# A twelve-layer macaron kernel: matmuls that nobody reads, two between expert tiles and eight ahead of the first

**Trace summary.** One profiled execution on the slowest core, in us unless ns is written; L12 is line 12 of the kernel. 1 busy time (PEld: TensorE's weight loads), 2 busy tenths in 40 slices (PEclk: granted clock), 3 DMA queues, 4 the chain that ended last, 5 costly groups with the idle time before them and its releaser, 6 DMA issues. The chain is left out here.

```text
span 2027.7 us, 27696 instructions
## 1 busy us (share of the span) xinstructions
PE 1552.8 (77%) x9006; PEld 870.9 (43%) x9006; DVE 1111.3 (55%) x2467; ACT 916.0 (45%) x2099; POOL 349.9 (17%) x497
## 2 busy tenths in 40 slices
PE   4798474999999676585499999995575676999668
PEld 3466472455555465475122222223465442222245
DVE  5466522333333433412788888876412676788556
ACT  3343233444444223122288788782112234777523
POOL 0110261000000062364130100000464001000000
PEclk7696595999999787688699999996798787999969
DMA  2000444201200344344420303002344015221000
GB/s 66 5 1 1 138 124 112 63 32 32 63 1 1 101 121 123 101 131 128 123 74 1 73 1 74 1 1 69 98 131 118 16 47 141 67 57 31 1 0 21
DMA packets 96333, 126.07 MB, mean 62 GB/s; under 512 B 14772, under 2 KB 65972, under 8 KB 95692
## 3 DMA queue, kind: packets, MB, share of 16 engines
q1 hardware_dynamic: 86540, 105.26, 18.2%
q0 software_dynamic: 7936, 16.27, 2.9%
q10 hardware_dynamic: 1728, 2.88, 0.7%
HBM read 87.57 MB, written 36.80 MB: 61 GB/s over the span
## 5 line engine op out<-in xcount | busy, mean ns | idle before, releaser
L1926 DVE TENSOR_REDUCE MAXI<-psum 128x2 f32<-128x1024 f32 x384 | 457.5, 1220 | 92.3 <-PE psum L1734 89.5
L1843 ACT ACTIVATE EX<-psum 128x512 f32<-128x512 f32 x768 | 412.9, 605 | 105.3 <-PE psum L1755 105.1
L1755 PE MATMUL psum<-QM,KM 64*128 64x512 bf16 x768 | 227.6, 384 | 28.9 <-ACT EX L1843 21.7
L2191 PE MATMUL psum<-EX,N 128*128 128x512 f32 x512 | 238.2, 608 | 0.0
L2249 ACT ACTIVATE EX<-psum 128x512 f32<-128x512 f32 x256 | 149.3, 599 | 174.3 <-PE psum L2183 174.3
L1734 PE MATMUL psum<-KM,QS 64*128 64x512 bf16 x768 | 185.1, 402 | 37.9 <-DVE MAXI L1926 15.6
L1765 PE MATMUL psum<-EX,VST 128*32 128x512 f32 x1536 | 203.6, 606 | 1.0 <-ACT OT L1857 1.0
L1030 POOL DMA_INDIRECT m_XG<-rows,m_ROWS x124 | 121.8, 982 | 398.3 <-DVE m_ROWS L1245 361.7
L1075 PE MATMUL psum<-m_DOWN,m_H 128*128 x992 | 145.9, 294 | 57.6 <-issue 32.1
L1283 DVE TENSOR_SCALAR m_Y<-psum 128x128 f32<-128x128 f32 x124 | 36.0, 290 | 279.9 <-PE psum L1075 168.0
L1062 PE MATMUL psum<-m_XT,m_W 128*128 128x128 f32 x992 | 149.6, 299 | 16.9 <-DVE m_XT L1276 12.8
(11 more groups left out here) (300 smaller groups left out, 2175.4 us busy)
## 6 DMA issues: line engine op xcount, KB each, us to landing
m_W<-in_w_dram SPq DMA_DIRECT2D x124, 256.0 KB
parts<-PART SPq DMA_DIRECT2D x36, 256.0 KB, 2.3
m_DOWN<-in_w_dram SPq DMA_DIRECT2D x32, 256.0 KB, 4.8
parts<-PART SPq DMA_DIRECT2D x12, 384.0 KB, 2.5
parts<-PART SPq DMA_DIRECT2D x36, 128.0 KB, 2.1
rows<-N SPq DMA_DIRECT2D x16, 256.0 KB, 3.9
N<-y SPq DMA_DIRECT2D x16, 256.0 KB, 4.3
parts<-FIX SPq DMA_DIRECT2D x16, 256.0 KB, 3.0
```

Source lines behind the costliest of these rows:

```text
L1755: pe.matmul(bank_of(("score", n, i)), KM[r, buf, g, m, kt * P:(kt + 1) * P], QM[r, n % 2, MAPS[at] // slots, :], start=True, stop=True).th ...
L1843: act.activation(EX[:, n % 2, kt, MAPS[j], :], bank_of(("score", n, i)), ACT.Exp, scale=SM_SCALE).then_inc(S["exp"].sem, 1)
L1926: dve.tensor_reduce(MAXI[:, n % 2, qt, columns], pair(i), AX, ALU.max, negate=True).then_inc(S["reduced"].sem, 1)
L2191: last = pe.matmul(banks[4 + j], N[:, n // per_b * TB + kt, :], EX[:, n % 2, kt, j, :], start=kt == 0, stop=kt == TB - 1)
```

**Starting point.**

| | before |
|---|---|
| median of 3 runs | 2027.41 us (2021.47 to 2031.89) |
| profiled execution, its own time | 2029.48 us |
| its span | 2027.7 us |
| mean granted TensorE clock | 0.864 |
| TensorE busy | 1552.8 us (77%) |
| VectorE busy | 1111.3 us (55%) |
| ScalarE busy | 916.0 us (45%) |
| GpSimd busy | 349.9 us (17%) |
| up matmuls (line 1062) | 992 instructions, 149.6 us busy |
| down matmuls (line 1075) | 992 instructions, 145.9 us busy |
| gathers / scatters | 124 each, mean 982 and 983 ns |

**Task.**

```python
def _L1_ffn_ref(x, router_w, router_b, w1, b1, w2, b2, game_emb):
    logits = jnp.einsum('bsh,he->bse', x, router_w) + router_b
    expert_idx = jnp.argmax(logits, axis=-1)
    out = jnp.zeros_like(x)
    for e in range(n_experts):
        mask = (expert_idx == e)[..., None]
        sel = x + 0.1 * game_emb[e]
        h = jax.nn.gelu(jnp.einsum('bsh,hi->bsi', sel, w1[e]) + b1[e], approximate=False)
        y = jnp.einsum('bsi,ih->bsh', h, w2[e]) + b2[e]
        out = jnp.where(mask, y, out)
    return out

def _L2_ffn_ref(x, router_w, w1, w2):
    xf = x.reshape(-1, d)
    probs = jax.nn.softmax(xf @ router_w.T, axis=-1)
    topv, topi = jax.lax.top_k(probs, 2)
    topv = topv / (topv.sum(axis=-1, keepdims=True) + 1e-09)
    cw = (jax.nn.one_hot(topi, e, dtype=xf.dtype) * topv[..., None]).sum(axis=1)
    h = jax.nn.gelu(jnp.einsum('td,edh->teh', xf, w1), approximate=False)
    y = jnp.einsum('teh,ehd->ted', h, w2)
    return jnp.einsum('te,ted->td', cw, y).reshape(b, s, d)
...
    x = x + 0.5 * _L1_ffn_ref(_layernorm(x, axis=-1), ...)
    x = x + _L1_attn_ref(_layernorm(x, axis=-1), L1_attn_weight)
    x = x + 0.5 * _L1_ffn_ref(_layernorm(x, axis=-1), ...)
    x = x + 0.5 * _L2_ffn_ref(_layernorm(x, axis=-1), ...)
    x = x + _L2_attn_ref(_layernorm(x, axis=-1), ...)
    x = x + 0.5 * _L2_ffn_ref(_layernorm(x, axis=-1), ...)
```

**Modification.** A new function issues n bf16 matmuls of 128 x 128 by 128 x 512 into a PSUM bank whose result nothing reads. Eight go to bank 4 after the places are inverted and before the first transposition. Two go, after each `down(r)` but the last, to the bank that `down(r + 1)` overwrites next; from r = 1 on TensorE first waits until VectorE has copied tile r - 1 out of that bank.

```diff
+                def unread(bank, n):
+                    for _ in range(n):
+                        pe.matmul(banks[bank], self.identb[:], OHS[:, 0:4, :].rearrange("p m t -> p (m t)"),
+                                  start=True, stop=True)
+
...
                 last.then_inc(S["inverted"].sem, 1)
 
+                unread(4, 8)
                 turn(0)
                 turn(1)
                 up(0)
...
                     if r + 1 < R:
                         up(r + 1)
                     down(r)
+                    if r + 1 < R:
+                        if r:
+                            pe.wait_ge(S["y"].sem, S["y"].at(r))
+                        unread(4 + (r + 1) % 2, 2)
                     if one and r in (2, 3, 6, 7):
                         bias((2, 3, 6, 7).index(r))
```

**After the run.** Change in run time: +0.68%.

| | before | after |
|---|---|---|
| median of 36 runs | 2029.13 us | 2042.55 us |
| ratio, 95% interval | | 1.0068 (1.0054 to 1.0082) |
| profiled execution, its own time | 2029.48 us | 2039.59 us |
| its span | 2027.7 us | 2037.8 us |
| TensorE busy, matmuls | 1552.8 us, 9006 | 1608.8 us, 9278 |

The change makes the kernel slower by 0.68%, 13.8 us; the prediction had expected about 2026 us, a little less than before. The ratio leaves out one slow run (2067.79 us) and is estimated by itself; the two medians differ by 13.4 us. TensorE is busy 56 us longer, and the span of the profiled execution grew by 10.1 us.

The account below looks back on a forecast made before the run. The prediction took GpSimd and the ring of three Y buffers to bound the expert loops. From 2027.4 us it took 5 for clock and added 4 for delays: about 2026 us, between 2008 and 2048.

Parts of the forecast that it names:

- 4 us for all delays: Whole kernel: perhaps 4 us lost to waits and to added matmuls running at the low clock.
- that overlap: Four expert loops: 120 added pairs, 0.4 us per tile, occupy about 50 us of TensorE, nearly all off the path.
- TensorE's slack in the other tiles: Expert loops: TensorE works about 1.9 us per tile, leaving roughly 3 us of gaps per three tiles of 9.1 us.
- The wait for Y: Between tiles: the added wait can push the next up matmuls about 0.5 us; later Y copies have near 2 us spare.
- way to the slower side: Expert loops: 0.5 us behind each late Y copy, 41 rounds of three tiles, 20 us more, no clock gain: 2048 us.
- The gain from the clock: Loop starts and later clock falls: up matmuls at the higher clock save 22 us at most, 5 us booked.
- The ring of Y buffers as a limit: Expert loops: GpSimd and the ring of three Y buffers set about 9.1 us per three tiles.

**Why the prediction was wrong.**

**The main cause, and the step that failed.** The kernel became slower mainly because the added matmuls in the last tiles of each loop lengthen them: by the traces 8 to 10 of the 13.8 us. The prediction put 120 pairs, about 50 us of TensorE, nearly all into gaps, from the timeline of tiles in which GpSimd still gathers, booked 4 us for all delays and 5 us of gain from a higher clock, and so expected 2026 us where 2042.6 was measured. The step that failed is that overlap. In the last eight tiles of each of the four loops (the late tiles; the others are the early ones) no gather is left. Once TensorE has caught up there it runs group after group without a gap, and the period of a tile is TensorE's own work: 1.89 us before, 2.33 with the pair, 2.76 with four matmuls. The 28 pairs that stand there lengthened these tiles from 57.9 to 67.5 us over the four loops between the two traces, of 13.6 us that the loops grew by and 13.8 us that the timing shows. Over nine traces they took 60.0 us on average without added matmuls (57.9 to 61.8), 68.3 with pairs (65.5 to 71.9) and 74.9 with four (one trace). With four matmuls in these tiles alone, and nothing elsewhere, the kernel was 12.4 us slower (ratio 1.0061, 1.0039 to 1.0084).

**What stays open.** By the timing, the late pairs alone gave 3.9 us and the early pairs with the eight 4.9, each with an interval of 4 us to either side. Half of what four late matmuls per tile cost would be 6.2 us, an estimate. So the timing alone does not say which of the two groups cost more in total; what it shows is that a matmul in the late tiles cost 0.11 us and one in the early tiles 0.017, each measured with four per tile.

**How much of the pair shows.** 28 pairs of 0.43 us would be 12.0 us; the traces show 8 to 10. The late stretch still has gaps, mostly before TensorE has caught up, and what falls into them is free: TensorE idled 10.0 us of the late tiles before and 6.2 after. With pairs in these tiles alone the timing gave only 3.9 us, with an interval of 0 to 8; it would not have settled the cause without the doubled dose. With four, too, the timing gave 12.4 us where that kernel's trace has the late tiles 15 to 17 us longer; that trace is of an execution 4.5 us above the kernel's median, which may be the difference, but it is not shown.

**TensorE's slack in the other tiles: right.** With four matmuls in each of the 92 early tiles and none elsewhere, 79 us of TensorE's work, the kernel was 6.1 us slower (ratio 1.0030, 1.0007 to 1.0052). The early tiles took 278.9 us in that trace; they took 275.4 to 279.8 in kernels with no matmul added to them. TensorE's idle time there fell from 65.6 to 15.7 us. A scatter and a gather of GpSimd take 2.57 us per tile, and with GpSimd's waits for late Y copies a tile takes 3.0 us, more than TensorE's 1.9 us and also more than its 2.76 with four matmuls. What the early pairs do cost, 4.9 us with the eight and without the late ones (1.0024, 1.0004 to 1.0044), is not located: the early tiles took 282.2 us in that kernel's trace and less in others with the same or more work.

**The wait for Y: right to book it small.** The prediction's way to the slower side, and the source of its upper bound of 2048 us, was half a microsecond behind each late Y copy, 20 us in all. The added waits without the matmuls gave 1.0007 (0.9988 to 1.0027), under 6 us. Slower came true, but by a way that the prediction did not name; that 2042.6 us lies below its upper bound is luck.

**The gain from the clock: wrong in size.** 5 us were booked for a higher clock. The granted clock around the first transposition of the first loop did rise, from 0.60 to 0.81 over nine microseconds, and the mean of the span from 0.864 to 0.869. But the eight matmuls ahead of the first tile themselves ran at 0.50, the high level came in the pause behind them, and the first two up groups ran at 0.50 again nearly to their end: 1.92 and 1.71 us against 1.92 and 1.92 before. Nor would a faster start have paid: GpSimd's eight gathers take 10.9 of the 12.9 us from the first gather to the first scatter, which stayed 12.9. With the eight alone, the first two up groups of the third loop took 1.06 us, and its start was no shorter (12.1 us against 11.6); that kernel gave 1.0000 (0.9966 to 1.0034). In the late tiles the clock was already at full level in three of four loops before, so that little was to be won where TensorE sets the time.

**The ring of Y buffers as a limit: wrong.** The prediction took GpSimd and the ring of three Y buffers for what sets 9.1 us per three tiles. GpSimd's part is right: three scatters and gathers take 7.7 us of it. The rest is a wait for a late Y copy, and that copy waits for TensorE's signal and not for a scatter: VectorE's wait for the scatter three tiles back was over at 1462.3 us, and the copy started at 1467.50.

The Trainium skill, "TensorE: Matmul & The Clock Gate", section "Wait — 56ns, not 53.3ns?", gives 215.7 ns from start to start for 512 columns at the higher level. The trace agrees: two of them lengthen a tile by 0.43 us, four by 0.87.

**What to carry to other kernels.**

A loop has more than one steady state: when a prefetch runs out, the engine that sets the period changes, here from GpSimd to TensorE within the last eight tiles. Before work is called free because it falls into gaps, read the timeline of the last tiles as well as of the middle, and count how many of the added instructions stand where there is no gap. Work that is meant to raise the clock pays only if the high level is there when the real work starts and if TensorE is what the stretch waits for; here neither held at the first loop's start. When a single dose is lost in the noise, double it in one stretch and leave the others empty.

**What the runs showed of the hardware that was not expected.**

In the early tiles, the engines behind TensorE are released in bursts, microseconds after its records say that the matmuls ended. Timeline of the kernel before, fourth loop, TensorE, then VectorE, ScalarE and GpSimd:

```profile
1461.81 1.06 PE L1075 MATMUL psum<-m_DOWN,m_H 128*128 x8
1462.70 0.27 PE L1054 MATMUL psum<-ident,m_XG 128*128 128x128 f32 x1
1462.81 1.06 PE L1062 MATMUL psum<-m_XT,m_W 128*128 128x128 f32 x8
...
1467.50 0.29 DVE L1283 TENSOR_SCALAR m_Y<-psum 128x128 f32<-128x128 f32 x1 [5.31 <-PE psum L1075]
...
1467.63 0.60 ACT L1153 ACTIVATE m_H<-psum 128x512 f32<-128x512 f32 x1 [2.42 <-remote]
...
1468.07 0.98 POOL L1036 DMA_INDIRECT y<-m_Y,m_ROWS  x1 [1.73 <-DVE m_Y L1283]
```

The Y copy belongs to the down group that ends at 1462.87 by the record, the gelu to the up group that ends at 1463.87; they start 4.6 and 3.8 us later, within 0.13 us of each other. The trace also has the arrival of the signals: that of the down group comes at 1467.48, and that of the up group at 1467.60. The gelu waits for TensorE's signals alone, and it starts with the Y copy. So the late Y copies, and the gaps that follow them on TensorE, come from late signals and not from the matmuls' recorded length. In most of the late tiles the copy follows at once; over all four loops of the kernel before, 27 of 88 early Y copies (without the first of each loop) start over 2 us behind the end of their down group, and 1 of 32 late ones. The Trainium skill, "Perfetto Trace Analysis", section "Tensor Engine Instruction (MATMUL, LD_WEIGHTS)", says that the end of a matmul in a profile is estimated and that its semaphore update is pushed only after PSUM acknowledges the write; the trace agrees in that the recorded end is not the moment of release. What holds the signals back in the early tiles, where gathers and weight loads run beside them, was not tried and stays open.
